# Reordering the opening, POOL's deviations and the additions of beta in a two-layer transformer kernel

**Profiler page.** The page is one execution under the profiler, slowest core; times in us unless marked ns, Lnnn a source line. Parts: engine busy times, 40 slices in busy tenths (PEclk is TensorE's granted clock), DMA queues, the critical chain, the costliest instruction groups (busy, mean ns, idle before and its releaser), DMA issues.

```text
span 392.7 us, 10016 instructions
## 1 busy us (share of the span) xinstructions
PE 370.2 (94%) x3258; PEld 330.7 (84%) x3258; DVE 287.6 (73%) x836; ACT 244.4 (62%) x563; POOL 222.4 (57%) x376
## 2 busy tenths in 40 slices
PE   6989999999899999999999999899998989999996
PEld 5868888787788887999999998677776879999996
DVE  3768888987979879764544599877878896775543
ACT  3756776575454352367876788767777768643550
POOL 3556555489677674603441777688886776541100
PEclk9899999999999999999999999999999999999999
DMA  7572212222412145559883632111110000010111
GB/s 241 175 217 68 74 44 58 61 92 67 119 55 94 73 184 179 150 151 284 249 279 124 187 89 62 56 53 55 56 56 3 2 3 2 2 54 28 39 44 55
DMA packets 31189, 38.14 MB, mean 97 GB/s; under 512 B 4386, under 2 KB 28323, under 8 KB 31139
## 3 DMA queue, kind: packets, MB, share of 16 engines
q1 hardware_dynamic: 28066, 29.11, 24.3%
q0 software_dynamic: 3072, 8.39, 6.4%
HBM read 24.90 MB, written 12.58 MB: 95 GB/s over the span
## 4 chain that ended last, share of the span: by engine, by line
PE 59%; DVE 17%; POOL 12%; issue 7%; ACT 2%; DMA 2%; SPq 0%; ACTq 0%; POOLq 0%; DVEq 0%
PE PS L333 10%; PE PS L334 9%; PE PS L335 9%; PE PS L2246 8%; PE PS L2264 8%; POOL rows_early L747 2%; PE PS L2081 2%; POOL x L772 2%; POOL rj L763 2%; PE PS L2304 2%; PE PS L1984 2%; PE PS L2189 1%; POOL xs_rows L704 1%; POOL sj L767 1%; DMA raw<-in_w_l 1%
## 5 line engine op out<-in xcount | busy, mean ns | idle before, releaser
L1086 ACT ACTIVATE arena_f<-PS,cols 128x256 f16<-128x256 f32 x64 | 26.5, 472 | 21.6 <-PE PS L2246 19.1
L333 PE MATMUL PS<-wfh,arena_r 128*128 x117 | 35.1, 300 | 2.1 <-DVE arena_r L1585 1.1
L333 PE MATMUL PS<-w0h,arena_r 128*128 128x256 f32 (+1 forms) x96 | 34.4, 358 | 1.6 <-ACT arena_f L909 1.2
L334 PE MATMUL PS<-wfl,arena_r 128*128 x117 | 33.0, 282 | 0.0
L335 PE MATMUL PS<-wfh,arena_r 128*128 x117 | 32.9, 281 | 0.0
L2246 PE MATMUL PS<-arena_r,w1h 128*128 128x256 f32 x128 | 31.2, 284 | 0.0
L2246 PE MATMUL PS<-arena_r,w1l 128*128 128x256 f32 x128 | 31.0, 283 | 0.0
L334 PE MATMUL PS<-w0l,arena_r 128*128 128x256 f32 (+1 forms) x96 | 30.9, 322 | 0.0
L335 PE MATMUL PS<-w0h,arena_r 128*128 128x256 f32 (+1 forms) x96 | 30.7, 319 | 0.0
L704 POOL DMA_INDIRECT xs_rows<-rows_early,posi x24 | 25.2, 1052 | 8.9 <-issue 6.8
L482 POOL TENSOR_TENSOR w1l<-raw,w1h 128x384 fp32r<-128x384 f32 (+1 forms) x14 | 12.7, 911 | 29.8 <-ACT w1h L468 29.7
(11 more groups left out here) (316 smaller groups left out, 1382.1 us busy)
## 6 DMA issues: line engine op xcount, KB each, us to landing
arena_f<-xs_rows SPq DMA_DIRECT2D x39, 128.0 KB, 2.5
ys_rows<-raw SPq DMA_DIRECT2D x19, 256.0 KB, 2.8
raw<-in_w_ffn SPq DMA_DIRECT2D x16, 241.0 KB, 2.8
raw<-in_w_l SPq DMA_DIRECT2D x12, 192.0 KB, 2.6
ctx_raw<-in_ctxT SPq DMA_DIRECT2D x16, 128.0 KB, 2.0
out<-arena_f SPq DMA_DIRECT2D x7, 256.0 KB, 2.1
raw<-in_w_l SPq DMA_DIRECT2D x5, 256.0 KB, 4.6
x<-in_x SPq DMA_DIRECT2D x1, 1280.0 KB, 6.2
```

The lines of the kernel that those rows point to most:

```text
L333: nc.tensor.matmul(out_ap, lh, rh, start=first, stop=False)
L334: nc.tensor.matmul(out_ap, lh, rl, start=False, stop=False)
L1086: nc.scalar.activation(md16[:, g % 2, n, :], PS[:, M_H[n // 2], (n % 2) * D:(n % 2 + 1) * D], ACT.Gelu, bias=cols[:, 2 * KC + n:2 * KC + n ...
```

**Timings so far.**

- median of 3 runs: 395.13 us (394.23 to 398.22)
- profiled execution: 394.49 us, span 392.7 us, granted clock 0.996
- TensorE (PE) busy: 370.2 us, 94%
- DVE busy: 287.6 us, 73%
- ScalarE (ACT) busy: 244.4 us, 62%
- POOL busy: 222.4 us, 57%
- TensorE busy, 0 to 10 and 10 to 16 us: 6.20 and 5.88 us
- granted clock there: 0.93 and 0.83

**Reference program.**

```
x = x + linear_attention(layernorm(x), ctx)   # 16 heads, feature map min(exp,1)+relu, sigmoid gate, Wkv Wq Wg Wo
x = x + moe(layernorm(x))                     # 8 experts, top 2, and a shared expert with its own gate
x = x + layernorm(rs * (softmax_attention(layernorm(x), ctx, mask) @ Wo + bo)) * gamma + beta
x = x + (gelu(f16(layernorm(x)) @ W0 + bias0) @ W1 + bias1)
```

**Change tried.** Opening: tiles 0 and 1 are transposed into two different banks, so the second transposes no longer wait for the first tile's residue. The warming products stay 15 in number, split 12 and 3 instead of 11 and 4, and the second lot is issued before TensorE's waits for the context parts (each product of the list is carried out as two matmuls). ScalarE splits both transposes ahead of the second weight piece; its split of the fifth weight piece, and DVE's residue of it, move into slot 0. DVE fills bias_r and ones_r before it waits for x, and makes the bias parts ahead of the moments of tiles 2 and 3.

First stage: in odd slots POOL computes the pair of deviations before the scattering and the weight residue instead of after them.

Third stage: POOL adds beta to one tile per slot up to slot 6, to none in slots 7 to 9, and to two tiles per slot from slot 10 until it has caught up.

```diff
-WARM = (11, 4)
+WARM = (12, 3)
+BETA_REST = (6, TILES - RING - 1)
...
         def transpose_x(pe, stage, t, r, bank):
             base = LN_BASE[stage]
             after(pe, xn_ready, t, 0, base)
-            after(pe, xT_lo, t, 1, base)
+            if stage or t != 1:
+                after(pe, xT_lo, t, 1, base)
...
+        def first_bank(t):
+
+            return B_TA if t == 1 else B_T
...
             def slot0(s):                      # POOL
...
                 if tile := s.tile(2):
                     ctx_lo_step(pool, *tile)
+                if s.ring == 1 and s.tile(4):
+                    pair_rstd((s.at + 3) // 2)
                 if tile := s.tile(-SCATTER_AFTER):
                     scatter(tile[0])
                 if tile := s.tile(0):
                     weights_lo_step(pool, 0, *tile)
-                if s.ring == 1 and s.tile(4):
-                    pair_rstd((s.at + 3) // 2)
...
+            def beta_tiles(slot):
+
+                first, last = BETA_REST
+                if slot <= first:
+                    return range(max(slot - 1, 0), slot)
+                done = first + 2 * max(slot - 1 - last, 0)
+                return range(min(done, slot - 1), min(done + 2 * (slot > last), slot, TILES))
...
-                if tile := s.tile(-1):
-                    add_beta(tile[0])
+                for t in beta_tiles(s.at):
+                    add_beta(t)
...
             split_hi(0)                        # ScalarE
-            xT_hi_step(act, 0, 0, 0, B_T)
+            xT_hi_step(act, 0, 0, 0, first_bank(0))
+            xT_hi_step(act, 0, 1, 1, first_bank(1))
             split_hi(1)
-            xT_hi_step(act, 0, 1, 1, B_T)
             split_hi(2)
             split_hi(3)
             ctx_hi_step(act, 1, 1)
-            split_hi(4)
...
+                if s.is_at(0):                 # ScalarE, slot 0, after v_ready
+                    split_hi(4)
...
+            setup()                            # DVE; without bias_parts
             dve.wait_ge(x_in[0], 32)
...
             split_w0(0)
-            xT_lo_step(dve, 0, 0, 0, B_T)
+            xT_lo_step(dve, 0, 0, 0, first_bank(0))
             split_w0(1)
-            xT_lo_step(dve, 0, 1, 1, B_T)
+            xT_lo_step(dve, 0, 1, 1, first_bank(1))
             split_w0(2)
             split_w0(3)
             dve.wait_ge(const_in, 16 * 3)
+            bias_parts(bg_raw[:, :], 2)
             for t in range(2, 4):
                 moments(t)
-            setup()
-            split_w0(4)
...
+                if s.is_at(0):                 # DVE, slot 0, after k_ready
+                    split_w0(4)
...
             def slot0(s):                      # TensorE
+                if s.is_at(0):
+                    keep_busy(WARM[1])
                 if tile := s.tile(0):
                     t, r = tile
 
                     after(pe, ctx_lo, t)
                     after(pe, ctx_hi, t)
-                    if s.is_at(0):
-                        keep_busy(WARM[1])
...
-                    transpose_x(pe, 0, *tile, B_T)
+                    transpose_x(pe, 0, *tile, first_bank(tile[0]))
```

More of the change, by code:

```diff
@@ L1188, in setup @@
                 nc.vector.tensor_copy(ones_r[:, :], ones[:, :]).then_inc(setup_v, 1)
-                bias_parts(bg_raw[:, :], 2)
             def route_setup(part):
```

**Effect.** The kernel now needs 0.69% less time.

The kernel after takes 391.98 us (median of 11 runs, 390.9 to 393.89), the kernel before 394.65 us (median of 11, 393.71 to 398.22). The ratio is 0.9931, with a 95% interval of 0.9914 to 0.9949: 2.7 us or 0.7% faster. A second set of runs gave 392.09 against 393.96 us, ratio 0.9951 (0.9938 to 0.9964). The profiled execution of the kernel after has a span of 390.8 us, 1.9 us less than that of before.

The account below looks back on a forecast made before the run. The prediction took TensorE, busy 94% of the span, to bound the kernel. Gains of 0.4 + 1.2 + 2.1 = 3.7 us, counted as 3.4, gave 391.7 us, range 389.8 to 394.3 us.

Parts of the forecast that it names:

- The step that took this from POOL's chain (2.1 us): Third stage, slots 7 to 9: three betas of 0.74 us leave POOL's gapless chain, saving 2.1 of 2.57 us of TensorE waits.
- Slot 2: First stage: deviations ahead of the 1.25 us weight residue end about 1.7 us earlier, removing TensorE's 1.20 us wait at 28.27 us.
- The opening's term of 0.4 us: Before tile 2's transposes: ScalarE's queue frees the normalisation at about 15.3 us instead of 15.69 us, 0.4 us.
- its other side: Opening: idling some 2 us before 16 us, a clock dip plus late delta or load costs about 4 us, giving 396 us.
- the allowance of 0.3 us: Whole sum: 3.7 us of gains counted as 3.4 us, since TensorE moving up may meet other waits.

**Why the prediction was right in the total and wrong in two terms.**

The forecast was 391.7 us, from a sum of three gains of which 3.4 us were counted: 0.4 us in the opening, 1.2 us in slot 2 of the first stage and 2.1 us in slots 7 to 9 of the third stage. 391.98 us was measured, against 394.65 us before.

**The main cause is the moved additions of beta.** With that part alone in the kernel before, it took 392.82 us against 394.33 us (ratio 0.995), 1.5 us of the 1.9 to 2.7 us that the whole change brought. In the third stage POOL runs without a gap through deviations, gathers and additions, and TensorE waited 0.84, 0.57 and 1.16 us for what hung on the deviations. With three additions of 0.74 us out of the way, two waits are 0.17 us each and the third is gone, and TensorE comes out 2.3 us ahead. The step that took this from POOL's chain (2.1 us) was right in mechanism and near in size.

**Its price was not in the sum.** The additions come back two to a slot, 1.60 us together, and I counted them as free, since POOL has gaps there. TensorE loses 0.6 us of the lead between 302 and 311 us in all five traces with beta moved, and in none of the two with changes elsewhere alone. The pair pushes POOL's next addition (of the normed delta, 0.92 us) onto a DVE product, which then takes 0.86 us instead of 0.40 us, and the moments, deviations and norm behind it come later; that this is all of the 0.6 us is read from the rows, not isolated. So the term is 1.7 us net, not 2.1 us.

**Slot 2 was right in the wait, wrong in taking the parts as additive.** The step was that with the deviations ahead of the weight residue TensorE's wait of 1.20 us for the tanh goes. It did go in the kernel after. But it goes with the opening's part alone as well (1.20 us ahead at the same place), and POOL's order alone left 0.70 us of it. By the times, POOL's order alone in the kernel before is worth 1.0 us (393.35 against 394.33 us, ratio 0.9965). As I read the rows, both act on one chain: weight chunk, POOL's residue, deviations, norm, tanh. One part brings the start of the chain forward, the other takes the residue out of it, and together they reach no further than one, 1.2 and 0.7 us ahead in two traces. Behind this wait stands another, ScalarE's for the load of a context tile (0.35 to 1.38 us in four of the traces, none in the first trace of the kernel after). With both POOL parts and no change of the opening the kernel took 391.8 us, with the opening's part too 392.09 us.

**The opening's term of 0.4 us was wrong: no gain of it was measured.** The transposes of tile 2 did come sooner, by 0.84 us and not 0.4 us: ScalarE's queue no longer stands ahead of the normalisation, which now waits for POOL's deviations and starts at 14.84 us, not 15.69 us. But with the opening's part alone the kernel took 394.51 us against 394.33 us. The interval of that ratio (0.9983 to 1.0022) would still hold 0.4 us; yet beside the two other parts the kernel without the opening's took 391.8 us, and with it 392.09 us. What the prediction named as its other side happened in the opening: TensorE stood idle for 1.66 us before those transposes, and the granted clock was 0.67 from 16 to 21 us, so that at 21 us it was 0.3 us behind the kernel before. The price of 4 us, for such a dip together with a late load, was far too high. Of 17 executions of the kernel after, seven had a mean granted clock of 0.999 or 1.000, with a median of 391.8 us, and the ten others (0.994 to 0.996, as both traces) 392.3 us: by this the fall costs some 0.4 us. With the idle stretch filled by eight matmuls the clock stayed at 1.00 and TensorE was 0.84 us further on at 21 us, but at 29 us nothing of it was left in the trace, where ScalarE waited 1.38 us for a load and TensorE 0.70 us behind it, and the kernel took 392.83 us, no less than the kernel after. That a load takes up the gain in the other executions too is not shown. The Trainium skill, "TensorE: Matmul & The Clock Gate", Part 1, says that the clock is either 1.2 or 2.4 GHz and that an idle TensorE falls to the lower one; this case's rows agree, with matmuls of 512 columns 0.43 us from start to start at 16.11 us in the kernel after and 0.23 us in the one with the stretch filled.

**A reordering that costs as much as it gives later.** This cost was not in the sum either. With the deviations ahead of the indirect stores and the weight residue, a DVE instruction of 0.69 us meets an indirect store and the residue near 91 us and takes 2.37 us, in all five traces with the new order and in none of the three without it. The Trainium skill, "SBUF — State Buffer", "SBUF: two separate sides", says that a DVE operation with two inputs in SBUF and a GpSimd operation that reads SBUF exclude each other for a whole instruction; this trace agrees in that the instruction ends 0.56 us after the residue beside it (93.21 us), though it had started 0.59 us before the residue, while the indirect store was being issued. TensorE waits 1.50 us there, and near 116 us 0.6 us for a weight residue that comes later than before. It comes out even, since the kernel before had a wait of 1.16 us at 105.9 us that is gone: the lead was 1.06 us at 66 us and 1.18 us at 121 us.

**Why the total was still near.** A part of it is luck. The sum started from 395.13 us, the median of three runs of the kernel before; on more runs that kernel took 394.65 us, 0.5 us less. The gain itself was forecast at 3.4 us and measured at 2.7 us, and at 1.9 us in the second set of runs (392.09 against 393.96 us). By the traces, opening and slot 2 together brought 1.2 us in one trace of the kernel after and 0.7 us in the other, and the third stage 1.7 us. Of these 2.9 and 2.4 us, 1.9 and 2.0 us are there at the end, since the traces lose 0.9 and 0.4 us in the expert stage, which varies by such amounts between executions. The missing gain of the opening and the 0.4 us by which the third stage fell short are together 0.8 us; the allowance of 0.3 us took up only part of that.

**What to carry to other kernels.**

Take the terms of a sum apart by the chain that they act on: two edits that shorten one wait are worth at most one wait, and what stands behind it (here, in some traces, a load) has to be read before a second edit is counted. An engine that is not the bottleneck is worth relieving where it runs without a gap and TensorE is seen waiting for it; where the work that was taken away is put back, look at what it pushes: here the pairs moved POOL's next instruction beside a DVE product, and the product took twice as long. A lead in the opening was worth nothing here, since TensorE then stood idle for the next tile, and in more than half of the executions its clock fell.

**What the runs showed of the hardware that I had not expected.**

- The granted clock fell in the middle of a kernel in which TensorE is busy 95% of the time: 0.83 from 290 to 300 us, 1.6 us lost, in the kernels with POOL's order alone and with the opening alone, after waits of 0.58 and 1.17 us (at 291.5 and 295.3 us in the first, 291.8 and 295.6 us in the second). The kernel before has the same waits and its trace does not show the fall. Three of 31 of its executions have a mean granted clock of 0.991, as low as the trace with the opening alone, which has two falls.
- A single DVE instruction beside POOL's work took 2.37 us instead of 0.69 us, and did so to 10 ns in five traces, at the same place. A DVE product of 0.40 us beside one POOL addition of 0.92 us took 0.86 us.
- The clock fall after an idle stretch of 1.66 us came in ten of 17 executions of the same kernel, by their mean granted clock.
- Two executions of the same opening differ by up to 1.0 us at 21 us (the traces with the old opening stand at 0, -0.25, -0.76 and -1.01 us), which is more than the 0.4 us that the edit to it was to bring.
